# Expert down product in float32r high and low parts, with VectorE's share and target work moved to the head of a beat

## What was changed

The down weights are loaded whole and split by POOL: eight copies to float32r (the high parts), then eight subtractions for the low parts. This stands in POOL's program behind the store of the last group's dense result. PE waits for all of it before the first down product. ACT's copy of the turned hidden rows now writes float32r, DVE subtracts it from PSUM for the low part, and PE does three float32r products for each of the two halves of the contraction. DVE's work on share and target moves from the end of its beat to the head, ahead of the new subtraction.

```diff
-        wd = s2("wd", [P, E, C, D])
+        wd_whole = beneath("wd_whole", [P, E, C, D])
+        wd_low = s2("wd_low", [P, E, C, D], F32R)
+        wd = s2("wd", [P, E, C, D], F32R)
...
-        mhidT = s2("mhidT", [P, 2, C, P])
+        mhidT = s2("mhidT", [P, 2, C, P], F32R)
+        mhidT_low = s2("mhidT_low", [P, 2, C, P], F32R)
...
             attention_ended(pool)
+            pool.wait_ge(s_wd, 16)
+            for e in range(E):
+                pool.tensor_copy(wd[:, e, :, :], wd_whole[:, e, :, :]).then_inc(s_wd_high, 1)
+            for e in range(E):
+                pool.wait_ge(s_wd_high, e + 1)
+                pool.tensor_tensor(wd_low[:, e, :, :], wd_whole[:, e, :, :], wd[:, e, :, :].bitcast(F32),
+                                   ALU.subtract).then_inc(s_wd_low, 1)
...
             def turn_mhid(t, r):
-                    pe.wait_ge(s_mhT, t - 1)
+                    pe.wait_ge(s_mhT_low, t - 1)
...
             def mdown(t, r, e):
-                pe.wait_ge(s_mhT, t + 1)
+                pe.wait_ge(s_mhT_low, t + 1)
...
-                    pe.wait_ge(s_wd, 16)
+                    pe.wait_ge(s_wd_low, E)
                 for c in range(C):
-                    mm = pe.matmul(ps[:, 6 + r, 0:D], mhidT[:, r, c, :], wd[:, bass.ds(e, 1), c, :].rearrange("p e i -> p (e i)"),
-                                   start=(c == 0), stop=(c == C - 1))
+                    high, low = (w[:, bass.ds(e, 1), c, :].rearrange("p e i -> p (e i)") for w in (wd, wd_low))
+                    to = ps[:, 6 + r, 0:D]
+                    pe.matmul(to, mhidT[:, r, c, :], high, start=(c == 0), stop=False)
+                    pe.matmul(to, mhidT[:, r, c, :], low, start=False, stop=False)
+                    mm = pe.matmul(to, mhidT_low[:, r, c, :], high, start=False, stop=(c == C - 1))
...
             def beat(b, four):      # VectorE; share and target (unchanged) now stand first
                 r = four % 2
...
+                if real(b - 2):
+
+                    dve.wait_ge(s_mhT, b - 1)
+                    if not isinstance(b, int) or b >= 4:
+                        dve.wait_ge(s_mdown, b - 3)
+                    dve.tensor_tensor(mhidT_low[:, r, :, :].rearrange("p c k -> p (c k)"), ps[:, 4 + r, 0:D],
+                                      mhidT[:, r, :, :].rearrange("p c k -> p (c k)").bitcast(F32), ALU.subtract)\
+                       .then_inc(s_mhT_low, 1)
```

More of the change, by code:

```diff
@@ L197, in program @@
                  "ylast order_t tiles zero padded wu wd split high low yin "
-                 "m_ps mT mT_low mup_ps mgate mu mhid mhT_ps mhT mdown meta parts portion target z zfence moe "
+                 "m_ps mT mT_low mup_ps mgate mu mhid mhT_ps mhT mhT_low wd_high wd_low mdown meta parts portion target z zfence moe "
                  "mss mms mrms mt my out").split()
@@ L206, in program @@
          s_order_t, s_tiles, s_zero, s_padded, s_wu, s_wd, s_split, s_high, s_low, s_yin, s_m_ps, s_mT, s_mT_low, s_mup_ps,
-         s_mgate, s_mu, s_mhid, s_mhT_ps, s_mhT, s_mdown, s_meta, s_parts, s_portion, s_target, s_z, s_zfence, s_moe, s_mss, s_mms,
+         s_mgate, s_mu, s_mhid, s_mhT_ps, s_mhT, s_mhT_low, s_wd_high, s_wd_low, s_mdown, s_meta, s_parts, s_portion, s_target, s_z, s_zfence, s_moe, s_mss, s_mms,
          s_mrms, s_mt, s_my, s_out) = (sems[name] for name in names)
@@ L341, in _ @@
             attention_ended(sp)
-            sp.dma_start(wd[:], ew2_in).then_inc(s_wd, 16)
+            sp.dma_start(wd_whole[:], ew2_in).then_inc(s_wd, 16)
             y_rows = y_mid.rearrange("g j p i -> (g j) p i")
@@ L1420, in beat @@
                 r = four % 2
+                if real(b - 2):
+                    t = b - 2
+                    if not isinstance(b, int) or b >= 4:
+                        dve.wait_ge(s_z, b - 3)
+                    for k, op in ((0, ALU.is_equal), (1, ALU.not_equal)):
+                        ins = dve.scalar_tensor_tensor(out=parts[:, r, k:k + 1], in0=meta[:, at(t), 1:2],
+                                                       scalar=number(t), in1=meta[:, at(t), 2 + k:3 + k],
+                                                       op0=op, op1=ALU.mult)
+                    ins.then_inc(s_parts, 1)
+                    dve.wait_ge(s_parts, b - 1)
+                    dve.tensor_tensor(portion[:, r:r + 1], parts[:, r, 0:1], parts[:, r, 1:2], ALU.add)\
+                       .then_inc(s_portion, 1)
+                if real(b - 3):
+                    k, t = (four - 3) % 4, b - 3
+                    if not isinstance(b, int) or b >= 7:
+                        dve.wait_ge(s_back[k], quarter(t - 4, k))
+                    dve.scalar_tensor_tensor(out=target[:, k:k + 1], in0=meta[:, at(t), 1:2], scalar=number(t),
+                                             in1=meta[:, at(t), 0:1], op0=ALU.not_equal, op1=ALU.add).then_inc(s_target, 1)
+                if real(b - 2):
+                    dve.wait_ge(s_mhT, b - 1)
+                    if not isinstance(b, int) or b >= 4:
+                        dve.wait_ge(s_mdown, b - 3)
+                    dve.tensor_tensor(mhidT_low[:, r, :, :].rearrange("p c k -> p (c k)"), ps[:, 4 + r, 0:D],
+                                      mhidT[:, r, :, :].rearrange("p c k -> p (c k)").bitcast(F32), ALU.subtract)\
+                       .then_inc(s_mhT_low, 1)
                 if real(b + 1):
@@ L1441, in beat @@
                                              op0=ALU.mult, op1=ALU.mult).then_inc(s_mhid, 1)
[L1443 to L1461, removed]
             tile_pipeline(dve, beat)
```

## What the kernel has to compute

```python
probs = jax.nn.softmax(xt @ router_w, axis=-1)
topw, topi = jax.lax.top_k(probs, K)
g = jax.nn.silu(jnp.einsum('td,edh->eth', xt, ew1)) * jnp.einsum('td,edh->eth', xt, ew3)
eo = jnp.einsum('eth,ehd->ted', g, ew2)          # the down product
sel = jnp.take_along_axis(eo, topi[:, :, None], axis=1)
moe_out = jnp.sum(topw[:, :, None] * sel, axis=1).reshape(b, s, d)
```

## Where the time went without the edit

| what | us |
|---|---|
| median of 3 runs (1428.99 to 1432.03) | 1429.96 |
| span of the profiled execution | 1425.1 |
| PE busy, whole span | 1215.9 |
| from 1200 to 1300 us: PE busy | 96.04 |
| the same 100 us: DVE busy | 66.47 |
| the same 100 us: ACT busy | 45.25 |
| the same 100 us: POOL busy | 39.09 |
| first up product of the expert stage starts at | 1154.34 |
| last up product records start at | 1365.42 |

### One profiled run, no edit

The page is one execution under the profiler, slowest core; times in us unless marked ns, Lnnn a source line. Parts: engine busy times, 40 slices in busy tenths (PEclk is TensorE's granted clock), DMA queues, the critical chain, the costliest instruction groups (busy, mean ns, idle before and its releaser), DMA issues.

```text
span 1425.1 us, 22831 instructions
## 1 busy us (share of the span) xinstructions
PE 1215.9 (85%) x7296; PEld 953.1 (67%) x7297; DVE 736.0 (52%) x1782; ACT 449.4 (32%) x947; POOL 443.8 (31%) x428
## 2 busy tenths in 40 slices
PE   0587899989989998999899989989996889999940
PEld 0365777767776777777677767776775767777730
DVE  2343654465346445643653474447345356666647
ACT  0142332333232223323322323233222234444432
POOL 0052150324124231503150324224140733333333
PEclk9798899999998998999899989998997899999975
DMA  5300000100010000000000100000011313333336
GB/s 133 125 2 9 21 31 1 36 8 30 0 43 0 30 19 24 20 10 29 15 30 0 42 1 30 15 0 0 30 59 75 138 56 107 108 110 109 117 135 234
DMA packets 38427, 70.60 MB, mean 50 GB/s; under 512 B 5757, under 2 KB 28160, under 8 KB 36480
## 3 DMA queue, kind: packets, MB, share of 16 engines
q1 hardware_dynamic: 27552, 48.68, 10.8%
q0 software_dynamic: 6672, 17.45, 3.3%
q10 hardware_dynamic: 4176, 4.13, 0.9%
HBM read 43.81 MB, written 27.48 MB: 50 GB/s over the span
## 4 chain that ended last, share of the span: by engine, by line
PE 73%; DVE 10%; ACT 7%; issue 5%; DMA 2%; POOL 1%; SPq 1%; DVEq 0%; ACTq 0%; POOLq 0%
PE ps L713 20%; PE ps L799 8%; PE ps L877 6%; PE ps L868 4%; PE ps L1038 4%; PE ps L816 4%; PE ps L830 4%; PE ps L870 4%; PE ps L869 4%; PE ps L719 3%; PE ps L792 2%; DMA x_in<-in_x 2%; PE ps L1017 2%; PE ps L1015 2%; PE ps L1016 2%
## 5 line engine op out<-in xcount | busy, mean ns | idle before, releaser
L419 POOL TENSOR_TENSOR kM<-kT,colv 128x1024 f32<-128x1024 f32 x64 | 121.7, 1913 | 164.5 <-DVE kT L1154 75.0
L400 POOL TENSOR_TENSOR vare<-mv,epsv 128x4 f32<-128x4 f32 x24 | 4.8, 200 | 474.6 <-DVE mv L1114 474.6
L1133 DVE TENSOR_REDUCE mx<-ps 128x16 f32<-128x1024 f32 x64 | 78.3, 1224 | 114.5 <-PE ps L799 114.5
L1163 DVE SCALAR_TENSOR_TENSOR gate<-gate,ps 128x512 f32<-128x512 f32 x64 | 44.0, 688 | 177.5 <-ACT gate L572 177.5
L533 ACT ACTIVATE pT<-ps 128x512 f32<-128x512 f32 x128 | 76.5, 597 | 187.4 <-PE ps L816 187.4
L713 PE MATMUL ps<-nT,attnw 128*128 128x512 f32 x256 | 119.7, 618 | 8.4 <-ACT nT L538 8.4
L877 PE MATMUL ps<-w,xT 128*128 128x256 f32 x512 | 124.0, 385 | 0.4 <-DVE xT L1167 0.4
L799 PE MATMUL ps<-kM,qE 128*128 128x256 f32 x512 | 123.8, 385 | 0.5 <-POOL kM L419 0.5
L526 ACT ACTIVATE probs<-scores 128x1024 f32<-128x1024 f32 x64 | 67.7, 1057 | 144.9 <-DVE scores L1135 144.9
L868 PE MATMUL ps<-hdT,w 128*128 128x512 f32 x256 | 109.2, 427 | 4.2 <-DVE xT L1167 2.8
L816 PE MATMUL ps<-ident,probs 128*128 128x128 f32 x512 | 80.9, 281 | 33.8 <-ACT probs L526 13.4
(11 more groups left out here) (162 smaller groups left out, 2373.7 us busy)
## 6 DMA issues: line engine op xcount, KB each, us to landing
m<-sent SPq DMA_DIRECT2D x72, 130.0 KB, 2.1
zg<-back SPq DMA_DIRECT2D x8, 1024.0 KB, 6.5
x_in<-in_x SPq DMA_DIRECT2D x16, 496.0 KB
wu_whole<-in_ew SPq DMA_DIRECT2D x1, 4096.0 KB, 13.6
my<-y_mid SPq DMA_DIRECT2D x32, 128.0 KB, 2.4
out<-my ACTq DMA_DIRECT2D x16, 252.0 KB
y_mid<-y SPq DMA_DIRECT2D x7, 512.0 KB, 3.0
attnw<-in_attn_w SPq DMA_DIRECT2D x1, 2048.0 KB, 12.9
```

What stands on the lines that cost most here:

```text
L419: pool.tensor_tensor(kM[:, j % 2, :, :, :, :].rearrange("p c s r k -> p (c s) r k"), src, own, ALU.mult)\
L1133: link("ab"[a], g, dve.tensor_reduce(mx[:, j % 2, :], both.rearrange("p s (r k) -> p (s r) k", k=SLOT), AX, ALU.max))
```

## On the chip

The kernel needs nearly the same time, 0.31% more.

| | before | after |
|---|---|---|
| median of 20 runs, us | 1428.8 (1426.06 to 1432.03) | 1431.95 (1429.79 to 1438.67) |
| ratio after to before | | 1.0031, 95% interval 1.0021 to 1.0041 |
| span of the profiled execution, us | 1425.1 | 1430.7 |
| first up product of the stage starts at | 1154.34 | 1155.92 |
| first down product starts at | 1160.97 | 1174.01 |

The change makes the kernel 0.31% slower.

What follows compares the result with a forecast made beforehand. The prediction took TensorE to set the pace in the expert stage, at 2.98 us a beat. It summed 21 us gained over 69 beats and 15 us lost once to 6 us gained: 1424 us, between 1413 and 1438 us.

Steps and rivals of the forecast that it cites:

- 0.30 us saved in each of 69 beats: Expert stage loop: 0.18 us from the shorter down product plus 0.12 us of TensorE idle time, 21 us in all.
- 15 us lost once: Start of expert stage: TensorE stands 13 us for GpSimd's split, and its lower clock costs about 2 us more.
- the forecast range: Whole kernel's time: between 1413 and 1438 us, around a predicted 1424 us.
- VectorE's additional subtraction of 0.42 us fits in a beat of 2.68 us, narrowly: VectorE in each expert beat: 0.42 us more on about 2.0 us of serial work still fits.
- The new order saves most of 0.15 us of idle time a beat, 0.12 us: TensorE ahead of the down product: ScalarE no longer waits for a late share, saving 0.12 us a beat.
- the 0.96 us that the forecast took as the down product's work: Down product before the change: four float32 records 0.24 us apart, 0.96 us in all.
- Short float32r matmuls come 0.13 us apart and save 0.18 us a tile: Down product: half the columns cost 0.13 us each, six take 0.78 us, saving 0.18 us.
- The split ends near 1174 us and TensorE stands still for 13 us: GpSimd from 1157.5 us: subtractions 9.6 us, copies 6.4 us; before, the first down product started at 1160.97 us.
- 6.4 us had been estimated: GpSimd's split at the stage's start: eight copies at an estimated 0.8 us each take 6.4 us.
- The strongest way to the other side: Down product: matmuls no faster than 0.16 us, only 0.12 us a beat (8 us) saved, 1437 us; chance of slower 0.34.

## Looking back

### Why the prediction was wrong

The forecast was a gain of 6 us, to 1424 us: 0.30 us saved in each of 69 beats, 21 us, against 15 us lost once at the start of the expert stage. The kernel lost 0.31%, 1428.8 to 1431.95 us. The time lies inside the forecast range, but on the other side. The loss came nearly as forecast: the first down product starts 13.0 us later, and about 1.4 us of lower clock follow. The gain did not: four beats fell only from 11.90 to 11.47 us, 0.11 us a beat, and from the first to the last down product the changed kernel takes 203.4 us where the one before took 210.4 us, so 7 us came in for 21.

The main cause: the float32r down product costs 24 us, more than the 20 us that the new order of VectorE's work brings. With the order alone the kernel took 1409.0 us, a ratio of 0.9863 to the kernel before; the whole change has 1.0031, and 1.0031 / 0.9863 = 1.017. Of these 24 us, about 17 hang on VectorE's subtraction for the low part of the hidden rows: with it left out (the third product taken with the high part again) the kernel took 1416.6 us, a ratio of 0.9912. Of the 17, 13.5 us are in the loop's fifteen passes of four beats (11.47 us against 10.57 us); in the two profiled executions 2.1 us more lie ahead of the first down product. The other 7 us are what remains between that kernel and the one with the order alone. The split makes its first down product start 11.2 us later (1171.95 us for 1160.72 us), and the short matmuls bring back only about 3 us of it (from there to the last down product 189.2 us for 192.5 us, the lower clock behind the standstill included).

1. **Forecast: VectorE's additional subtraction of 0.42 us fits in a beat of 2.68 us, narrowly. Outcome: this is the step that failed.** The forecast put its cost at nothing; it measured about 17 us. VectorE's busy time did fit, at 78.4 us in 100. But in three beats of four the low part was ready only 0.14 to 0.30 us before the down product that needs it; without the subtraction ScalarE's copy of the same rows is ready 0.75 to 0.9 us before. TensorE runs its program in order and stands at that wait until it ends, so it reads less far ahead. It reached the load of seven expert numbers at the loop's head late: the load started 0.6 us before the last matmul ahead of it, against 1.2 us without the subtraction. So the load, 1.38 us long, showed as 0.86 us of idle time once in four beats. Taking only the load out changed that for a direct wait of about 0.5 us for the subtraction, also once in four beats (four beats 11.19 us, after 11.47 us). Taking only the subtraction out covered the load again (0.12 to 0.18 us, four beats 10.57 us). The forecast asked whether VectorE's work fits in a beat; it should have asked how long before its use each result is ready.

2. **Forecast: The new order saves most of 0.15 us of idle time a beat, 0.12 us. Outcome: too small.** Alone it brought four beats from 11.90 us to 10.88 us, 0.255 us a beat, and 1.4% of the kernel. The idle time of TensorE in the profile before was only part of it. The rest was in the down product's matmuls: before the change, in 56 of 72 tiles TensorE's register instructions for the down product ran only 0.1 us ahead of its first matmul, and there the four float32 records stand 0.25 us apart (the forecast read 0.24 us); in the 16 tiles with 0.3 us or more they stand 0.215 us apart. With the order changed 54 of 72 tiles have the closer spacing. So the 0.96 us that the forecast took as the down product's work is 0.86 us when TensorE has read ahead.

3. **Forecast: Short float32r matmuls come 0.13 us apart and save 0.18 us a tile. Outcome: right spacing, smaller saving.** They came 0.12 us apart. Against the float32 product with the closer spacing the beat fell from 2.69 us (order alone) to 2.55 us (load and subtraction left out), that is 0.14 us.

4. **Forecast: The split ends near 1174 us and TensorE stands still for 13 us. Outcome: right in size, half the reason.** It ended at 1173.31 us, and TensorE stood for 11.13 us. That the end came out so close is luck: GpSimd began 1.5 us later than said, and its eight copies took 4.50 us where 6.4 us had been estimated. The first beat with a down product then took 1178.04 - 1174.01 = 4.03 us instead of about 2.65 us, at a lower matmul rate (0.21 us between short matmuls, then 0.12 us). Behind the 11.13 us of standstill the granted clock was 0.50 of 2.4 GHz from 1174.0 to 1176.5 us, the lower level, and 1.00 from 1178 us on. So 1.4 us for the clock, where 2 had been put. But the trace named VectorE as the releaser. With the split computed into a buffer and no engine waiting for it, the kernel still stood for 10.63 us and took 1435.48 us. With no split at all it stood for 0.42 us and took 1423.78 us. In the run without the subtraction TensorE waited for the split's results directly, 10.15 us. Both reasons exist side by side and end together, so that removing the wait alone brought nothing.

5. **The strongest way to the other side, matmuls no faster than 0.16 us apart and 1437 us, did not happen.** The kernel came out slower for another reason.

What stays open: why the stage begins at different times. Its first up product starts 1.6 us later in the changed kernel (1155.92 us for 1154.34 us), but over all nine profiled executions this start lies between 1154.2 and 1158.8 us, in kernels with either down product: 1154.30 us with only the subtraction left out, 1157.78 us in the kernel before with only the load taken out. So it is not shown to be a cost of the change. No run puts the subtraction ahead of the share and the target, so it is not shown whether the 17 us belong to the subtraction as such or to its place behind them. That TensorE is held by its wait is inferred from the starts of its instructions and from what leaving out the subtraction changes; the queue itself is in no row.

### What to carry to other kernels

When two parts of a change touch one loop, time each alone: here a reordering worth 20 us was hidden under a product that cost 24 us. In a loop with an in-order engine, look at the margin between the moment a result is ready and the moment it is used, not at whether the producer's busy time fits; a margin near zero takes away the engine's lead, and costs that the lead had covered, such as a register load at the loop's head, come to light. A long job on GpSimd ahead of a stage is priced twice: by who waits for it, and by which VectorE operations it holds.

### What the runs showed of the hardware

**GpSimd holds VectorE, even over several instructions.** While GpSimd copied and subtracted 128x512 tiles, VectorE's 128x1 operation that reads the same small tile twice took 0.716 us the first time and 10.406 us the second, against 0.21 us otherwise; it was released about when the eighth subtraction ended (1173.3 us), not between two of them. The run that computed the split for nobody shows the same hold, 10.55 us for the pair; without the split the pair took 0.34 us. VectorE's copy of 128x4 numbers took 0.16 us during GpSimd's copies. Before the change the same copy took 2.22 us beside GpSimd's one addition of 1024 elements a partition, which ran from 1153.94 to 1156.31 us:

```profile
1153.94 2.37 POOL L481 TENSOR_TENSOR y<-y,rt 128x1024 f32<-128x1024 f32 x1 [1.84 <-DVE rt L1180]
...
1154.11 2.22 DVE L1424 COPY meta<-m 128x4 f32<-128x4 f32 x1
```

This warning stood in the profile before and was overlooked. The Trainium skill, "SBUF — State Buffer", section "Who interferes with whom", says that a VectorE instruction with two SBUF inputs contends with a GpSimd instruction that reads SBUF, and that the port pair they share is an exclusive lock. The trace agrees on the kind of operation, with 10.406 us; that the hold lasts over eight instructions in a row goes beyond what that section says.

**A load of seven registers on TensorE's queue took 1.06 us in the kernel before, 1.38 us after, and 1.27 us with VectorE's order alone.** It showed as 0.17 us, 0.86 us and no idle time. It started 1.0, 0.6 and 1.5 us before the last matmul ahead of it, so the idle time follows the lead more than the load's own length. The Trainium skill, "Runtime: NRT & Kernel Launch", section "Instruction fetch mechanics", gives about 200 ns a register for this instruction, in a page that describes it as a load from HBM; here the numbers come from SBUF. Seven registers would be an estimated 1.4 us by that page, which is near the upper end of what the traces show.
